# One decoder layer on one core: another order of the lead-up to the first expert matmul, and of the last two blocks' layer norms

## The chip, the cores and the metric

One core of a Trainium2 chip runs the kernel. The metric is the device time of one execution in microseconds (us). The kernel before took 702.76 us, the median of three runs (702.59 to 703.09). One more execution was profiled; all durations of instructions in this document come from profiled executions.

## The reference

x is 128 sequences of 64 tokens of 128 values, in fp32. Three parts follow each other, each added to its input and layer-normed (eps 1e-5, no scale or shift):

```
attention: q, k, v = x W + b, 16 heads of 8; scores = q k / sqrt(8) - slope[head] * key position
           softmax over the 64 keys, values, output projection Wo, bo
experts:   h = relu(proj_in[e] x), o = proj_out[e] h, for all 8 experts (256 hidden each)
           gate[token, e] = sum of the context weights of that token whose index is e (64 of them)
           sum over e of gate * o
FFN:       x W[idx] + b[idx], idx = argmax(log_softmax(logits) + gumbel(u)), one idx for all tokens
```

## The kernel before, in words

The 8192 tokens are 16 blocks of 512 (8 sequences). x is held token-major (4 tiles of 128x128) and feature-major (128x512). The expert weights, x1 (the result of the first layer norm) and the hidden values are split in a high and a low part, and each product takes three matmuls: high by high, low weights by high, high weights by low (L975 to L977 for the hidden values, L995 to L998 for the experts' output). There are 16 chunks of 128 hidden values in a block, one for each slot of a step.

The kernel is a software pipeline of steps t = 0 to 16. Step t has the experts of block t, the attention of block t+1, the scores, maxima and gates of block t+2, the projection of keys and queries of block t+3, and the finish of block t-1: its last expert output, the second layer norm, the FFN and the third layer norm. Each of a step's 16 slots names by hand what each engine does in it (tables such as EXP_AT, MAX_AT, NORM_AT and constants such as X2_SLOT, at the top of the file). Every engine runs its own list in order, and semaphores tie the lists together. Step 15 has no attention left, only the experts of block 15 and the finish of block 14; step 16 only finishes block 15.

What an engine does in a slot, as far as the text needs it:

- TensorE (step at L1079): the three matmuls of the next chunk (hidden, L967), the output of a chunk two slots back (expert_out, L986), transposes (L1004), scores, logits, value products (weigh, L1047) and the FFN matmul at FFN_SLOT (L1133).
- VectorE (L836): relu and gate in one instruction (L853); the low half of the even chunks (low_part, L828); maxima over the scores, one eighth of a block at a time (maximum, L780); the softmax division (normalise, L789); sums and statistics of the layer norms (L819, L825, L868, L885, L912).
- ScalarE (L636): the high half of each chunk (L634), exponentials (L608), and the scaling of all three layer norms (scale_out, L611), four tiles of 128x128 each with ln_rs as scale and ln_shift as bias.
- GpSimd (L528): the low half of the odd chunks (L505), five of the eight gate picks and the tree of adds over them (L476 to L489), x2b = x2 plus FFN bias (L548), and rstd (L464): add eps, negate the mean, power -0.5, their product ln_shift.
- SP issues all DMAs, in program order.

The odd chunks make a round of two slots: VectorE's product (L853), ScalarE's high half (L634), GpSimd's low half (L505), and VectorE's next odd product, which overwrites the buffer.

In a step, block t-1 is finished with x1's sum in slot 2, rstd of the second norm behind it on GpSimd (RSTD1_SLOT 2), scaling in slot 4, transposes in 5, the FFN in 6, sum and statistics in 7, and rstd of the third norm in slot 9 (RSTD2_SLOT); its output is scaled in slot 15.

The lead-up (the functions ramp, L396, L512, L691, L920 and L1185) does what steps -3 to -1 would: it loads and splits the expert weights, computes key and query projections of blocks 0, 1 and 2, all of the attention of block 0, and the maxima of block 1. A projection becomes scores by way of DRAM: k_parts and q_parts are written out and read back as k_stack, q_stack (all heads stacked) and k_heads, q_heads (spread over cleared tiles, L368, L376). The maxima of a block are transposed, split (mh, ml) and sent by DMA to two rows of q_heads (send_max, L388), which the logits wait for. The block's gates go to DRAM and come back broadcast to all partitions (spread_gates, 2 MB). Until the weights are split their raw form lies in the tiles gates[:, 1], hid and ln_x; the eight FFN operators lie in the upper half of gates[:, 1] until the chosen one is masked (choose_ffn, L763) and summed out (sum_ffn, L770). The gates of block 1 are read into that tile, so SP waits in step 0 for SETUP_END, the count of VectorE's last setup instruction. Setup instructions are counted in one semaphore, s_set, and SETUP_BIAS, SETUP_MAX, SETUP_IN, SETUP_OUT and SETUP_END are the counts that others wait for.

In the lead-up TensorE's list is: projections of block 0, its values, projections of block 1, eight scores and the maxima's transposes of block 0, eight logits with the four value products between them, two scores of block 1, transposes of the attention's output, output projection of block 0, values of block 1, keys of block 2, four scores, x1's transposes, queries of block 2, two scores. Then start (L979) issues the first expert matmul once the weights and both projections of block 2 are done. The fourth value product writes over the first region of its bank ps_at, so it waits for the first normalisation (otok_done).

## Time and profile before

| | |
|---|---|
| median of three runs | 702.76 us |
| profiled execution: time, span | 702.94, 701.1 us |
| TensorE busy, of the span | 648.0 us (92%) |
| VectorE | 558.9 us (80%) |
| GpSimd | 529.0 us (75%) |
| ScalarE | 400.7 us (57%) |
| chain that ended last | TensorE 43%, VectorE 32%, GpSimd 11%, issue 10% |
| mean granted TensorE clock | 0.957 |

The time is that of the whole execution; the span goes from the first to the last instruction. The chain is followed back from the last instruction, at each step to what released it. "Issue" is time for which the profile names no cause. DVE is VectorE, ACT ScalarE, POOL GpSimd, PE TensorE. The granted clock is 1.00 at TensorE's upper level and 0.50 at its lower one. In the lines below "[x <-ENGINE tile line]" is the idle time of the engine just ahead of the instruction, and what ended it.

### The profile page before, as it was taken

What the parts mean: (1) busy time and instruction counts of PE and PEld (TensorE: products, weight loads), DVE (VectorE), ACT (ScalarE), POOL (GpSimd) and SP (SyncE); (2) the same over time, 40 slices, a digit from 0 to 9 for tenths busy, and PEclk for the clock granted to TensorE, in tenths of its full rate; (3) what the DMA queues carried; (4) which work ended last, traced back from release to release, by engine and by line L of the source; (5) the groups of instructions that cost most, each with busy time, mean ns of one, the idle gap of its engine ahead of it and who ended that gap; (6) DMA issues with size and microseconds to landing.
All of it is one profiled execution on the core that took longest, in us unless ns stands there. A gap on an engine that the chain in (4) does not pass through costs nothing.

```text
span 701.1 us, 15223 instructions
## 1 busy us (share of the span) xinstructions
PE 648.0 (92%) x5442; PEld 491.7 (70%) x5442; DVE 558.9 (80%) x1237; ACT 400.7 (57%) x750; POOL 529.0 (75%) x616
## 2 busy tenths in 40 slices
PE   4586999999999999999999999999999999999881
PEld 2264677777777878777777778777777778777651
DVE  6847887969879797969879797969878797967752
ACT  3524457483856667483846667483756667484542
POOL 6653758889798878888798878888798878845542
PEclk9557999999999999999999999999999999999995
DMA  6994535244433626244443526244433625021000
GB/s 191 260 253 127 181 104 197 86 137 145 147 144 120 201 90 210 88 132 147 150 145 122 199 90 215 83 147 144 138 144 114 206 91 190 11 94 46 16 15 15
DMA packets 55914, 93.49 MB, mean 133 GB/s; under 512 B 5400, under 2 KB 43160, under 8 KB 53784
## 3 DMA queue, kind: packets, MB, share of 16 engines
q1 hardware_dynamic: 55840, 92.53, 41.0%
q8 instruction: 43, 0.70, 0.4%
q14 instruction: 31, 0.25, 0.1%
HBM read 74.95 MB, written 17.04 MB: 131 GB/s over the span
## 4 chain that ended last, share of the span: by engine, by line
PE 43%; DVE 32%; POOL 11%; issue 10%; ACT 2%; DMA 1%; DVEq 0%; SPq 0%; POOLq 0%; ACTq 0%
DVE hid L853 9%; PE ps_moe L995 6%; DVE hid_l L833 5%; PE ps_moe L998 5%; PE ps_moe L996 4%; DVE o_tok L803 4%; PE ps_hid L975 4%; PE ps_hid L977 4%; POOL hid_l L505 4%; PE ps_hid L976 4%; DVE ln_st L819 3%; POOL ln_rs L470 3%; PE ps_at L1004 3%; DVE smax L785 2%; PE ps_soft L1025 2%
## 5 line engine op out<-in xcount | busy, mean ns | idle before, releaser
L853 DVE SCALAR_TENSOR_TENSOR hid<-ps_hid,gates 128x512 f32<-128x512 f32 x256 | 175.7, 686 | 97.6 <-POOL hid_l L505 72.3
L634 ACT ACTIVATE hid_h<-hid 128x512 fp32r<-128x512 f32 x256 | 160.8, 630 | 160.7 <-DVE hid L853 158.8
L505 POOL TENSOR_TENSOR hid_l<-hid,hid_h 128x512 fp32r<-128x512 f32 x128 | 165.4, 1292 | 82.1 <-ACT hid_h L634 52.5
L995 PE MATMUL ps_moe<-hid_h,wout_h 128*128 128x512 f32 x256 | 115.1, 450 | 0.0
L975 PE MATMUL ps_hid<-x1h,win_h 128*128 128x512 f32 x256 | 109.2, 427 | 5.5 <-issue 4.6
L998 PE MATMUL ps_moe<-hid_l,wout_h 128*128 128x512 f32 x256 | 103.0, 402 | 2.2 <-DVE hid_l L833 1.2
L977 PE MATMUL ps_hid<-x1l,win_h 128*128 128x512 f32 x256 | 101.4, 396 | 0.0
L976 PE MATMUL ps_hid<-x1h,win_l 128*128 128x512 f32 x256 | 101.3, 396 | 0.0
L996 PE MATMUL ps_moe<-hid_h,wout_l 128*128 128x512 f32 x256 | 100.1, 391 | 0.0
L833 DVE TENSOR_TENSOR hid_l<-hid,hid_h 128x512 fp32r<-128x512 f32 x128 | 98.9, 772 | 0.5 <-ACT hid_h L634 0.2
L489 POOL TENSOR_TENSOR picked<-picked 128x1024 f32<-128x1024 f32 (+4 forms) x80 | 86.2, 1077 | 4.7 <-DVE picked L813 0.8
L785 DVE TENSOR_REDUCE smax<-ps_soft 128x8 f32<-128x512 f32 x128 | 83.8, 680 | 2.9 <-PE ps_soft L1025 2.0
L476 POOL TENSOR_SCALAR picked<-ge 128x256 f32<-128x256 int32 x80 | 76.5, 956 | 10.0 <-DMA ge<-in_gate_e 8.7
L608 ACT ACTIVATE probs<-ps_soft 128x512 f32<-128x512 f32 x128 | 70.2, 588 | 8.7 <-PE ps_soft L1042 8.4
L1061 PEld LDWEIGHTS ps_at<-vals,probs 128*64 128x64 f32 x2048 | 68.9, 143 | 8.5 <-issue 8.4
L1061 PE MATMUL ps_at<-vals,probs 128*64 128x18 f32 x2048 | 70.0, 214 | 2.8 <-DVE o_tok L803 2.8
L478 POOL TENSOR_TENSOR picked<-picked,gw 128x256 f32<-128x256 f32 x80 | 62.4, 780 | 6.7
L995 PEld LDWEIGHTS ps_moe<-hid_h,wout_h 128*128 128x128 f32 x256 | 48.0, 188 | 21.2 <-issue 14.2
L998 PEld LDWEIGHTS ps_moe<-hid_l,wout_h 128*128 128x128 f32 x256 | 48.0, 188 | 20.9 <-DVE hid_l L833 8.1
L975 PEld LDWEIGHTS ps_hid<-x1h,win_h 128*128 128x128 f32 x256 | 48.6, 190 | 19.1 <-issue 7.8
L615 ACT ACTIVATE ln_x<-ln_x,ln_shift,ln_rs 128x128 f32<-128x128 f32 x128 | 52.3, 479 | 11.4 <-POOL ln_shift L472 11.4
L467 POOL TENSOR_SCALAR ln_ve<-ln_mv 128x4 f32<-128x4 f32 x48 | 21.0, 438 | 49.8 <-DVE ln_mv L825 48.5
(114 smaller groups left out, 1035.1 us busy)
## 6 DMA issues: line engine op xcount, KB each, us to landing
gates<-gate_dram SPq DMA_DIRECT2D x16, 2048.0 KB, 7.5
k_heads<-k_dram SPq DMA_DIRECT2D x64, 96.0 KB
q_stack<-q_dram SPq DMA_DIRECT2D x16, 384.0 KB, 3.5
k_stack<-k_dram SPq DMA_DIRECT2D x16, 384.0 KB, 3.6
q_heads<-q_dram SPq DMA_DIRECT2D x64, 96.0 KB
xt<-in_x_t SPq DMA_DIRECT2D x16, 256.0 KB, 3.3
k_dram<-k_parts SPq DMA_DIRECT2D x16, 256.0 KB, 2.0
q_dram<-q_parts SPq DMA_DIRECT2D x16, 256.0 KB, 2.0
```

The lines of the kernel that those rows point to most:

```text
L505: nc.gpsimd.tensor_tensor(hid_l[:, c % HB, :], hid[:, c % HB, :], hid_h[:, c % HP, :].bitcast(F32), ALU.subtract).then_inc(low_odd, 1)
L634: nc.scalar.activation(hid_h[:, c % HP, :], hid[:, c % HB, :], ACT.Copy).then_inc(high_done, 1)
L785: nc.vector.tensor_reduce(smax[:, j // 2, 8 * (j % 2):8 * (j % 2) + 8], ps_soft[score_unit(b, j) % 3][:].rearrange("p (h k) -> p h k", k=L ...
L833: nc.vector.tensor_tensor(hid_l[:, c % HB, :], hid[:, c % HB, :], hid_h[:, c % HP, :].bitcast(F32), ALU.subtract).then_inc(low_even, 1)
L853: nc.vector.scalar_tensor_tensor(out=hid[:, c % HB, :], in0=ps_hid[c % 2][:], scalar=0.0, in1=gates[:, s.eu, c // 2, :], op0=ALU.max, op1= ...
L975: nc.tensor.matmul(ps_hid[c % 2][:], win_h[:, w], x1h[:, s.eu, :], start=True, stop=False)
L976: nc.tensor.matmul(ps_hid[c % 2][:], win_l[:, w], x1h[:, s.eu, :], start=False, stop=False)
L977: nc.tensor.matmul(ps_hid[c % 2][:], win_h[:, w], x1l[:, s.eu, :], start=False, stop=True).then_inc(pe_hid, 1)
L995: nc.tensor.matmul(ps_moe[:], wout_h[:, w], hid_h[:, c % HP, :], start=(c == 0), stop=False)
L996: nc.tensor.matmul(ps_moe[:], wout_l[:, w], hid_h[:, c % HP, :], start=False, stop=False)
L998: nc.tensor.matmul(ps_moe[:], wout_h[:, w], hid_l[:, c % HB, :], start=False, stop=(c == NC - 1)).then_inc(pe_moe, 1)
L1061: last = nc.tensor.matmul(ps_at[L * n:L * n + L, at + VH * m:at + VH * (m + 1)], probs[:, j % 2, m, n, :], vals[:, s.au, j, H // 2 * n + m ...
```

## The change

In the lead-up: VectorE does the choice of the FFN operator and three picks before it clears q_heads; SP waits for q_stack's landing before it reads k_stack, loads w_in after the head loads of block 0, sends block 0's maxima before it loads w_out, writes block 1's gate rows before it reads block 1's stacks, and sends block 1's maxima before it reads block 2's; the fourth value product of block 0 and its normalisation use the bank ps_hid[0]; TensorE projects the values of block 1 ahead of block 0's output projection, and has that ahead of block 1's scores; the projections of block 2 use ps_pf and ps_moe and come after three of the scores; x1 of block 0 is scaled by VectorE, a tile at a time (subtract the mean, multiply by rstd), transposed tile by tile, and GpSimd computes rstd without the negated mean ahead of it. TensorE waits for block 2's queries only before the first expert output. In step 0, choose_ffn goes to slots 4 and 5 and sum_ffn to 7 and 9 of VectorE.

At the end: in step 15 the work on block 14 from x2b on is five slots later (x2 itself is scaled three slots later), and in step 16 x2 and the output are scaled by VectorE, tile by tile, with the same rstd as above.

```diff
-SETUP_BIAS, SETUP_MAX, SETUP_IN, SETUP_OUT, SETUP_END = 1, 3, 12, 14, 18
+SETUP_MAX, SETUP_BIAS, SETUP_IN, SETUP_OUT, SETUP_END = 2, 3, 12, 14, 18
...
+        self.lag = 5 if t == NB - 1 else 0
...
                 sp.wait_ge(k_out, 32)
                 heads_k(0, 0)
                 read_q(0, 0)
-                for n in range(2):
-                    load_w(n, w_in)
+                sp.wait_ge(qstack_in, 16)
                 read_k(0, 0)
                 sp.wait_ge(s_zero, 2)
                 heads_q(0, 0)
+                for n in range(2):
+                    load_w(n, w_in)
                 load_gate(1, 1)
+                send_max(0)
                 for n in range(2, 4):
                     load_w(n, w_out)
                 sp.dma_start(xtok[:, 0, :, :], x_tok[0]).then_inc(ld_xtok[0], 16)
-                send_max(0)
                 write_k(1, 1)
                 write_q(1, 1)
                 load_xt(2, 0)
+                write_gates(at(-1))
                 read_k(1, 1)
                 read_q(1, 1)
                 heads_k(1, 1)
-                spread_gates(at(-1))
+                read_gates(at(-1))
+                heads_q(1, 1)
                 sp.dma_start(xtok[:, 1, :, :], x_tok[1]).then_inc(ld_xtok[1], 16)
                 load_gate(2, 0)
-                heads_q(1, 1)
                 sp.dma_start(ff_all[:, :, 0:D], ffn_w).then_inc(s_ffw, 16)
                 sp.dma_start(ff_all[:, :, D:2 * D], ffn_b.broadcast_to([P, NOPS, D])).then_inc(s_ffw, 16)
-                stack_k(2, 0)
-                stack_q(2, 0)
+                write_k(2, 0)
+                write_q(2, 0)
+                send_max(1)
+                read_k(2, 0)
+                read_q(2, 0)
...
-                if s.attend:
+                if s.attend and s.fixed != 0:
...
+            def rstd_first(n, b):
+
+                pool.wait_ge(ln_var[n], b + 1)
+                nc.gpsimd.tensor_scalar(ln_ve[:, n, :], ln_mv[:, n, :, 1], EPS, None, ALU.add).then_inc(ln_eps[n], 1)
+                pool.wait_ge(ln_eps[n], 2 * b + 1)
+                nc.gpsimd.tensor_tensor(ln_rs[:, n, :], ln_ve[:, n, :], minus_half[:], ALU.pow).then_inc(ln_rstd[n], 1)
+                nc.gpsimd.tensor_scalar(ln_nm[:, n, :], ln_mv[:, n, :, 0], -1.0, None, ALU.mult).then_inc(ln_eps[n], 1)
+                pool.wait_ge(ln_eps[n], 2 * b + 2)
+                pool.wait_ge(ln_rstd[n], b + 1)
+                nc.gpsimd.tensor_tensor(ln_shift[:, n, :], ln_nm[:, n, :], ln_rs[:, n, :], ALU.mult).then_inc(ln_shifted[n], 1)
...
-                    for n in range(5):
+                    for n in range(2):
+                        sum_gates(s, n)
+                    if s.attend:
+                        rstd_first(0, 0)
+                    for n in range(2, 5):
                         sum_gates(s, n)
                     last_sum(s)
-                rstd(0, 0)
...
+                        (rstd if s.t < NB else rstd_first)(1, s.fb)
+                    if s.finish and c == X2B_SLOT + s.lag:
+                        if s.t < NB:
+                            pool.wait_ge(ln_out[1], s.fb + 1)
+                        else:
+                            pool.wait_ge(last_tile[0], NT)
...
+                    if s.finish and c == RSTD2_SLOT + s.lag:
+                        (rstd if s.t < NB else rstd_first)(2, s.fb)
...
+                    if s.finish and s.t < NB and c == X2_SLOT + max(s.lag - 2, 0):
                         scale_out(1, s.fb, x2)
-                    if s.finish and c == X2T_SLOT:
+                    if s.finish and c == X2T_SLOT + s.lag:
...
+                    if s.finish and s.t < NB and c == Y_SLOT:
...
                 exps(s, 3)
-                high_parts(wout_h, 3)
+                high_parts(wout_h, 2)
                 for j in range(4, 8):
                     exps(s, j)
+                high_parts(wout_h, 3)
                 out_turned(0)
                 keep_vals(s)
-                high(ps_hid[0], kh, bks, pe_k, k_out, 2, kh_done)
-                scale_out(0, 0, x1[:, 0, :, :])
+                high(ps_pf, kh, bks, pe_k, k_out, 2, kh_done)
+                high(ps_moe, qh, bqs, pe_q, q_out, 2, qh_done)
                 x1_high(0, 0)
-                high(ps_hid[1], qh, bqs, pe_q, q_out, 2, qh_done)
...
+                    if s.finish and c == VAR2_SLOT + s.lag:
...
-                    if s.fixed == 0 and c in (4, 6):
-                        sum_ffn(c // 2 - 2)
+                    if s.fixed == 0 and c in (4, 5, 7, 9):
+                        {4: lambda: choose_ffn(0), 5: lambda: choose_ffn(1), 7: lambda: sum_ffn(0), 9: lambda: sum_ffn(1)}[c]()
...
+                    if s.t == NB and c == X2_SLOT:
+                        scale_last(1, x2)
+                    if s.finish and c == SUM_SLOT + s.lag:
...
+                    if s.finish and c == STAT_SLOT + s.lag:
...
+                    if s.t == NB and c == Y_SLOT:
+                        scale_last(2, y)
...
+            def scale_first():
+
+                dve.wait_ge(ln_rstd[0], 1)
+                for j in range(NT):
+                    nc.vector.tensor_scalar(x1[:, 0, j, :], ln_x[:, 0, j, :], ln_mv[:, 0, j, 0:1], ln_rs[:, 0, j:j + 1],
+                                            ALU.subtract, ALU.mult).then_inc(first_tile if j < NT - 1 else ln_out[0], 1)
+
+            def scale_last(n, dst):
+
+                dve.wait_ge(ln_rstd[n], NB)
+                for j in range(NT):
+                    nc.vector.tensor_scalar(dst[:, j, :], ln_x[:, n, j, :], ln_mv[:, n, j, 0:1], ln_rs[:, n, j:j + 1],
+                                            ALU.subtract, ALU.mult).then_inc(last_tile[n - 1], 1)
...
+                dve.wait_ge(s_rows, 16)
+                dve.wait_ge(s_pick, 1)
+                choose_first()
+                for n in range(PICKV):
+                    pick_expert(at(-2), PICKP + n)
                 nc.vector.memset(q_heads[0:ROWS, :, :, :], 0.0).then_inc(s_zero, 1)
                 low(ps_hid[0], kl, kh, bks, kh_done, 1, kl_done)
                 low(ps_hid[1], ql, qh, bqs, qh_done, 1, ql_done)
-                for n in range(PICKV):
-                    pick_expert(at(-2), PICKP + n)
                 dve.wait_ge(s_rest, 16)
                 dve.wait_ge(s_setp, SETUP_P)
                 bias()
-                choose_first()
...
-                for n in range(2, 4):
-                    low_parts(wout_l, wout_h, n)
+                low_parts(wout_l, wout_h, 2)
                 normalise(s, 0)
-                normalise(s, 1)
-                for j in range(2):
-                    maximum(1, j)
+                dve.wait_ge(otok_done, 1)
+                normalise(s, 1, ps_hid[0])
+                low_parts(wout_l, wout_h, 3)
                 x_sum(0, 0)
                 stats(0, 0)
                 dve.wait_ge(ln_stat[0], 1)
                 variance(0, 0)
-                for j in range(2, 6):
+                for j in range(3):
                     maximum(1, j)
-                low(ps_hid[0], kl, kh, bks, kh_done, 2, kl_done)
-                choose_ffn()
+                scale_first()
+                low(ps_pf, kl, kh, bks, kh_done, 2, kl_done)
+                maximum(1, 3)
                 x1_low(0, 0)
-                for j in range(6, 8):
-                    maximum(1, j)
-                low(ps_hid[1], ql, qh, bqs, qh_done, 2, ql_done)
+                maximum(1, 4)
+                maximum(1, 5)
+                low(ps_moe, ql, qh, bqs, qh_done, 2, ql_done)
+                maximum(1, 6)
+                maximum(1, 7)
...
-                    pe.wait_ge(kl_done, 3)
-                    pe.wait_ge(ql_done, 3)
...
+                        pe.wait_ge(ql_done, 3)
...
+                if j == 3 and s.t >= 0:
...
+                    if s.finish and c == X2T_SLOT + s.lag:
+                        if s.t < NB:
+                            pe.wait_ge(ln_out[1], s.fb + 1)
...
+                        if s.t < NB:
+                            tiles_t(ps_pf, lambda j: x2[:, j, :], pe_x2t)
+                        else:
+                            for j in range(NT):
+                                pe.wait_ge(last_tile[0], j + 1)
+                                last = nc.tensor.transpose(ps_pf[:, P * j:P * (j + 1)], x2[:, j, :], ident)
+                            last.then_inc(pe_x2t, 1)
+                    if s.finish and c == FFN_SLOT + s.lag:
...
-                weigh(s, 3)
-                score(1, 1, 0)
-                score(1, 1, 1)
+                weigh(s, 3, ps_hid[0])
                 pe.wait_ge(otok_done, 2)
                 tiles_t(ps_at, lambda j: o_tok[:, j, :], pe_ot)
+                values(1)
                 project_out(0)
-                values(1)
-                pe.wait_ge(kl_done, 2)
-                keys(2, 0, ps_hid[0])
-                for j in range(2, 6):
+                for j in range(3):
                     score(1, 1, j)
-                pe.wait_ge(ln_out[0], 1)
-                tiles_t(ps_at, lambda j: x1[:, 0, j, :], pe_x1t)
-                pe.wait_ge(ql_done, 2)
-                asks(2, 0, ps_hid[1])
-                score(1, 1, 6)
-                score(1, 1, 7)
+                pe.wait_ge(vals_done, 2)
+                keys(2, 0, ps_pf)
+                pe.wait_ge(rows_done, 1)
+                asks(2, 0, ps_moe)
+                score(1, 1, 3)
+                for j in range(NT):
+                    if j < NT - 1:
+                        pe.wait_ge(first_tile, j + 1)
+                    else:
+                        pe.wait_ge(ln_out[0], 1)
+                    last = nc.tensor.transpose(ps_at[:, P * j:P * (j + 1)], x1[:, 0, j, :], ident)
+                last.then_inc(pe_x1t, 1)
+                for j in range(4, 8):
+                    score(1, 1, j)
```

## Rows read from the trace of the kernel before

**Rows 1.** Stages: us; PE, PEld, DVE, ACT, POOL busy; granted clock; DMA share; GB/s.
```profile
103.30:143.00 39.70, 39.05 (x342) 30.10 (x341) 33.11 (x77) 23.14 (x44) 32.81 (x39) 1.00 0.41 135
62.20:103.30 41.10, 39.15 (x321) 29.37 (x322) 35.47 (x60) 20.15 (x36) 23.52 (x25) 0.93 0.45 148
681.90:701.10 19.20, 3.86 (x17) 2.92 (x16) 3.88 (x18) 4.48 (x10) 4.65 (x9) 0.59 0.07 27
```

**Rows 2.** Chain that ended last, in the lead-up: start us, us, what.
```profile
17.02 2.08 DVE choice L750
...
19.12 4.89 DVE smax L785 x8
...
27.09 3.66 DMA q_heads<-ml
...
40.57 0.47 DVE rden L794
...
42.67 1.92 PE ps_at L1061 x32
...
45.89 1.13 PE ps_at L1004 x4
...
47.69 2.07 PE ps_at L1181 x8
49.76 1.71 PE ps_pf L1169 x8
...
60.16 2.06 issue
```

**Rows 3.** VectorE's timeline, lead-up: start us, us, line, what [idle before].
```profile
10.38 3.47 DVE L924 MEMSET q_heads<- 96x4096 uint32 x1 [0.80 <-issue]
...
14.97 1.61 DVE L813 SCALAR_TENSOR_TENSOR picked<-ge,gw 128x256 f32<-128x256 int32 x3
...
26.34 0.21 DVE L754 TENSOR_SCALAR choice<-choice,pick 128x8 f32<-128x8 f32 x1
...
56.85 2.58 DVE L768 TENSOR_TENSOR gates<-gates,choice 128x1024 f32<-128x1024 f32 x2
...
63.88 0.69 DVE L853 SCALAR_TENSOR_TENSOR hid<-ps_hid,gates 128x512 f32<-128x512 f32 x1 [1.87 <-PE ps_hid L977]
```

**Rows 4.** GpSimd's timeline, lead-up.
```profile
16.73 5.38 POOL L489 TENSOR_TENSOR picked<-picked 128x1024 f32<-128x1024 f32 x5 [0.76 <-DVE picked L813]
```

**Rows 5.** DMA issues of the whole run: KB each, median us to landing.
```profile
gates<-gate_dram SPq DMA_DIRECT2D x16, 2048.0 KB, 7.5
...
gates<-in_ffn_b SPq DMA_DIRECT2D x1, 512.0 KB, 11.4
...
q_heads<-ml SPq DMA_DIRECT2D x16, 16.0 KB, 2.2
```

**Rows 6.** VectorE's timeline, step 0.
```profile
76.83 0.69 DVE L853 SCALAR_TENSOR_TENSOR hid<-ps_hid,gates 128x512 f32<-128x512 f32 x1 [1.83 <-POOL hid_l L505]
...
78.83 2.01 DVE L771 TENSOR_REDUCE ffwb<-gates 128x128 f32<-128x1024 f32 x1
```

**Rows 7.** VectorE's timeline, step 15.
```profile
661.29 0.69 DVE L853 SCALAR_TENSOR_TENSOR hid<-ps_hid,gates 128x512 f32<-128x512 f32 x1 [2.32 <-POOL hid_l L505]
...
672.98 0.69 DVE L853 SCALAR_TENSOR_TENSOR hid<-ps_hid,gates 128x512 f32<-128x512 f32 x1 [2.34 <-POOL hid_l L505]
...
678.65 0.69 DVE L853 SCALAR_TENSOR_TENSOR hid<-ps_hid,gates 128x512 f32<-128x512 f32 x1 [0.76 <-POOL hid_l L505]
```

**Rows 8.** Chain that ended last, step 16.
```profile
684.02 0.88 DVE ln_st L819 x4
...
685.71 0.23 POOL ln_nm L468
...
686.02 1.04 POOL ln_rs L470
...
687.76 1.26 ACT ln_x L615 x3
```

More of the change, by code:

```diff
@@ L242, in decoder_layer @@
         s_setp = sem("s_setp")
-        s_zero = sem("s_zero")
+        s_zero, s_pick = sem("s_zero"), sem("s_pick")
         s_sett = sem("s_sett")
@@ L556, in step @@
                             last_sum(s)
-                    if s.finish and c == RSTD2_SLOT:
-                        rstd(2, s.fb)
+                    if s.finish and c == RSTD2_SLOT + s.lag:
+                        (rstd if s.t < NB else rstd_first)(2, s.fb)
                     if s.attend and c == RSTD0_SLOT:
@@ L665, in step @@
                         out_turned(s.ab)
-                    if s.finish and c == Y_SLOT:
+                    if s.finish and s.t < NB and c == Y_SLOT:
                         scale_out(2, s.fb, y)
@@ L723, in _ @@
         def _(dve):
-            nc.vector.memset(pick[:], 0.0)
+            nc.vector.memset(pick[:], 0.0).then_inc(s_pick, 1)
             nc.vector.memset(k_heads[0:ROWS, :, :, :], 0.0).then_inc(s_zero, 1)
@@ L761, in choose_last, with choose_ffn @@
                 did(nc.vector.tensor_scalar(choice[:, 10, :], iota, pick[:, 4:5], None, ALU.is_equal))
-            def choose_ffn():
+            def choose_ffn(n):
                 dve.wait_ge(s_ffw, 32)
-                for n in range(2):
-                    part = ff_all[:, 4 * n:4 * n + 4, :]
-                    did(nc.vector.tensor_tensor(part, part, choice[:, 10, 4 * n:4 * n + 4].unsqueeze(2).broadcast_to([P, 4, 2 * D]), ALU.mult))
+                part = ff_all[:, 4 * n:4 * n + 4, :]
+                did(nc.vector.tensor_tensor(part, part, choice[:, 10, 4 * n:4 * n + 4].unsqueeze(2).broadcast_to([P, 4, 2 * D]), ALU.mult))
             def sum_ffn(n):
@@ L857, in step @@
                         variance(1, s.fb)
-                    if s.finish and c == VAR2_SLOT:
+                    if s.finish and c == VAR2_SLOT + s.lag:
                         variance(2, s.fb)
@@ L1045, in logit, with weigh @@
                 last.then_inc(pe_logit, 1)
-            def weigh(s, j):
+            def weigh(s, j, bank=ps_at):
                 pe.wait_ge(exp_done, 8 * s.ab + 2 * j + 2)
@@ L1060, in weigh @@
                     for n in range(2):
-                        last = nc.tensor.matmul(ps_at[L * n:L * n + L, at + VH * m:at + VH * (m + 1)], probs[:, j % 2, m, n, :],
+                        last = nc.tensor.matmul(bank[L * n:L * n + L, at + VH * m:at + VH * (m + 1)], probs[:, j % 2, m, n, :],
                                                 vals[:, s.au, j, H // 2 * n + m, :], start=True, stop=True)
```

30 lines of the change are left out of this document (13 added, 17 removed).

## The prediction

> **What bounds the kernel now.** I read the span and granted clock first, then the busy time by stage. In a middle step TensorE is busy for 39.05 of 39.70 us and no other engine passes 33.11 [rows 1]: that part is TensorE's, and the change doesn't touch it. Two stages are nobody's: the 62.2 us ahead of the first expert matmul (60.16+2.06, [rows 2]), and the end, where TensorE is busy for 3.86 of 19.20 us at a mean clock of 0.59 [rows 1]. So for the lead-up and for step 16 I went by the chain of work that ended last: what counts there is each link of the chain, not how full an engine is. Step 15, which has experts but no attention, I read in VectorE's timeline with its idle times [rows 7]. The profiled execution took 702.94 us with a span of 701.1; the median of the runs shown, 702.76, is 0.2 lower.
>
> **The lead-up, part by part.** Times are those of the trace, shifted by what went before.
> (a) The choice of the FFN operator: a subtraction of 8 elements held VectorE for 2.08 us, right ahead of the first maximum at 19.12 [rows 2]. Its like takes 0.21 [rows 3]; GpSimd was in its tree of adds, 5.38 us [rows 4]. The choice and the picks now go ahead of the clearing of q_heads. VectorE's queue after: its two low parts end at 9.6 (the clearing at 10.38 had 0.8 idle before it, [rows 3]), choice 0.5, three picks 1.6, clearing 3.5 [rows 3], two low parts 1.3, bias 0.3. Maxima start at 17.0 and not 19.1: **-2.1**. The head loads of q wait for the clearing, now at 15.2; logits need them only at 27. SP gets a new wait, for q_stack's landing; behind it stand the loads of k_stack, q_heads, w_in and, after the maxima's send, w_out. By my count w_in is there before ScalarE turns to it and w_out in time; if not, ScalarE stands in front of the exponentials (a rival).
> (b) The send of block 0's maxima took 3.66 us to land [rows 2], with weight loads around it; the median of the run is 2.2 [rows 5]. I take 2.4, nearest to the median since w_out now starts behind the send: **-1.2** (bounds 0 and -1.5). The earlier place of block 1's send I put at nothing: it waited for VectorE, not for SP. SP's new wait for the gate rows holds block 1's reads behind it, which have some 10 us of cover.
> (c) The fourth value product gets a bank of its own. It waited for the first normalisation (40.57 to 42.67), took 1.92, and the second normalisation followed to 45.89 [rows 2]: 5.3 us. Now the product lies beside the first normalisation (2.1) and the second (1.3) follows at once, 3.4: **-1.9**.
> (d) Block 1's value projection, 1.71, goes ahead of block 0's output projection. It covers ScalarE's copy (from the transposes' end at 47.02 to 47.69, [rows 2]) but is 1.0 longer: **+1.0**. Sum so far -4.2: the output projection ends at 45.6, not 49.76 [rows 2].
> (e) Then the sum, 0.7, and from the statistics' start to the power's end 2.73 (684.02 to 685.71 plus 1.04, since the negated mean no longer stands between, [rows 8]): 49.1. VectorE has three maxima in front (4.89/8 = 0.61 each, [rows 2]), so it comes to the four tiles at 49.5. No row has a subtract-and-multiply of 128x128: statistics of that size go at 0.22 each (0.88/4), ScalarE's tiles at 0.42 (1.26/3) [rows 8]. I take 0.25, next to VectorE's own row; bounds 0.15 and 0.42. x1 is ready at 50.5. TensorE has three scores (1.6), keys and asks (1.7 each at half clock) and a score (0.5) in its queue: free at 51.1, so TensorE is late next. Transposes 1.1, ScalarE 0.65, VectorE's low half 0.7: x1's low half ends at 53.6, and not at 60.16 [rows 2]. Of these 6.6 us, 2.58 are choose_ffn, gone from VectorE's queue [rows 3].
> (f) TensorE's wait for block 2's ask, 2.06 us [rows 2], moves behind the first expert matmul. VectorE still has four maxima and a low part, 3.1 us, ahead of the first expert product: it starts at 56.7, not 63.88 [rows 3]. Lead-up: **-7.1**.
>
> **Given back in step 0.** choose_ffn now stands in slots 4 and 5 (1.29 each, half of 2.58, [rows 3]); the sums over operators move from slots 4 and 6 to 7 and 9 (2.01 each, [rows 6]). Before, the first sum lay in VectorE's wait for a low half, which left 1.83 idle even so [rows 6]. From there VectorE was the late one, with only tenths to spare. Now just the first choose lies in that cover, and 1.29+2.01+2.01 stand where 2.01 stood: 3.3, less some tenths: **+2.9**. With the cover gone it would be 4.6; if TensorE's 41.10-39.15 of idle [rows 1] took 1.95 of it, 1.0.
> The gates of block 1 wait on SP for the last sum, and the head loads of block 2 and the writes of block 3 are queued behind. I put that at nothing: the sum ends some 8 us before the step does, the gates land in 7.5 [rows 5], and their first user comes 4 us into the next step, which leaves about 5 of cover. From there the steps are TensorE's and pass on what is left: **-4.2**.
>
> **Step 15.** A round of two slots goes VectorE, ScalarE, GpSimd, VectorE. From 672.98 to 678.65 are two rounds, 2.83 each; from 661.29 to 672.98 are three, 11.69 [rows 7], or 3.2 over three such rounds. In them lie x2b and the second rstd on GpSimd ahead of low halves, the sum and statistics on VectorE, and TensorE's wait for x2. Moved five slots on, they leave these rounds: -3.2. They come back near the end: sum and statistics (0.69+0.88) less the 0.76 that VectorE idles in a round [rows 7], +0.8; transposes and FFN matmuls on TensorE and the rstd ahead of the last low half, +0.6. **-1.8** (bounds -3.0 and +0.5). The output of block 14 is scaled later; nobody waits for it.
>
> **Step 16.** Twice: no negated mean, 0.31 (686.02-685.71); and from the power's end at 687.06 to 689.02 (shift, then ScalarE's tiles) it is 1.96 [rows 8], which becomes 1.1: **-1.17** each. Once: the transposes (1.13 at this clock, [rows 2]) follow tile by tile and 0.35 is left: **-0.8**. Together -3.1 (bounds -1.8 and -3.9).
> The Trainium skill (VectorE: DVE Perf Modes, The perf-mode tier table) has fp32 tensor_scalar in SBUF at two elements a cycle; as an estimate from that page a tile would be 0.07 us shorter, and this sum 0.5 lower. No row here shows it.
>
> **Sum:** -4.2-1.8-3.1 = -9.1 on 702.94 gives 693.8; beside the median, 693.7.
>
> **The rivals.**
> Contention (0.15): VectorE is held while GpSimd adds, as the 2.08 against 0.21 shows [rows 2, 3]. The moved works lie beside GpSimd again: the choice beside its picks (0.9), the scale tiles beside the tree's third add, which now follows rstd (0.7), a choose_ffn beside a pick (1.0). +2.6: 696.3. The Trainium skill (GPSIMD Engine Reference, Key points) has this rule, contention with VectorE's two-port modes and two-input instructions, and it speaks against this change; the trace agrees as far as that one pair of rows goes.
> The clock comes up earlier (0.12): step 0 had a mean of 0.93 [rows 1], so half clock for 0.14 x 41.1 = 5.8 us, which costs 2.9. If a busier TensorE keeps it up there, 690.8. Against it: VectorE is the late one soon after.
> The lead-up is lost (0.12): w_out late in front of the exponentials, or a debt in step 0 near 7 us. The end alone stays: 702.76-4.9 = 697.9.
> Slower (0.04): block 1's gates, released at the last sum. Between release and use lie 8+4 = 12 us; the kernel is slower from a landing of 12+9.1+1.4 = 22.5. At the pace of the bias load (11.4 for 512 KB, [rows 5]) 2 MB take 45.6, 33.6 too many: 727.2. Against it: 7.5 is the median, and little else moves then.
> No effect at all (0.02) needs a debt in step 0 of 12, beyond any row.
>
> **How the numbers follow.** The forecast has 0.55. The range, 690.8 to 697.9, goes from the clock case to the end alone, and takes in the bounds of (b), (e), step 0 and the end one at a time; outside lie the slower case, no effect and the tails. 0.2% (1.4 us) is what a measurement of this kernel can tell. Faster 0.93, same 0.03, slower 0.04.
>
> **What would show it.** The first maximum near 17.0; the send landing near 27.5; the fourth value product without a wait; x1's low half done near 53.6; the first expert product near 56.7; step 1's transposes of the maxima 4.2 earlier than 103.3; step 16 at 16.1 us instead of 19.2. It would be wrong with a first product after 60, a wait for gates in step 1, ScalarE waiting for w_out, scale tiles over 0.42, or a step 15 as long as before.

## The result, and the profile after

The changed kernel took 697.14 us, the median of 4 runs (696.23 to 698.91); the kernel before took 702.67 beside it (4 runs, 700.99 to 703.09). The ratio is 0.9945, with a 95% interval of 0.9927 to 0.9962: faster by 5.5 us or 0.55%, where 9.1 was forecast. The profiled execution took 698.91, with a span of 696.9 and a mean granted clock of 0.958; against the profiled one of before (702.94) that is 4.0 less. The median lies 1.8 under the profiled execution, so all parts below are read as differences between two profiled executions.

The transposes of the maxima (`ps_pf<-rest,smax`) open each step on TensorE, which makes them a ruler:

```
us              before   after    difference
step 0 opens     63.64    56.24    -7.40
step 1 opens    103.31    99.82    -3.49
step 2 opens    143.00   143.16    +0.16
step 15 opens   615.09   614.75    -0.34
last copy of the experts' output (ScalarE)
                681.95   680.61    -1.34
end of the span 701.1    696.9     -4.2
```

The lead-up came out 7.4 shorter, step 0 gave 3.9 of it back, and **step 1 gave back the rest, 3.65**. What is left is the end: 1.0 in step 15 and 2.9 in step 16. Of the 7.4, 0.4 is luck: the first load of x landed at 3.90 and not at 4.32 (TensorE's first matmul), ahead of everything that was edited, and over the runs of this document it landed anywhere from 3.90 to 4.64.

The timeline of the changed kernel in the lead-up, VectorE and then TensorE (start us, busy us, line, what, idle before):

```profile
9.26 0.58 DVE L783 TENSOR_SCALAR choice<-rows,pick 128x8 f32<-128x8 f32 x1
...
16.84 4.88 DVE L817 TENSOR_REDUCE smax<-ps_soft 128x8 f32<-128x512 f32 x8
...
45.79 0.69 DVE L962 TENSOR_TENSOR ln_x<-ps_at,xtok 128x512 f32<-128x512 f32 x1 [1.76 <-issue]
...
49.49 1.80 DVE L944 TENSOR_SCALAR x<-ln_x,ln_mv,ln_rs 128x128 f32<-128x128 f32 x4
...
52.46 0.68 DVE L967 TENSOR_TENSOR x1l<-ps_at,x1h 128x512 fp32r<-128x512 f32 x1
...
56.11 0.68 DVE L885 SCALAR_TENSOR_TENSOR hid<-ps_hid,gates 128x512 f32<-128x512 f32 x1
```

```profile
28.13 0.85 PE L1095 MATMUL ps_soft<-q_heads,k_stack 101*64 101x256 f16 x6 [5.34 <-DMA q_heads<-ml]
...
37.62 1.87 PE L1114 MATMUL ps_hid<-vals,probs 128*64 128x18 f32 x32
...
43.78 1.91 PE L1241 MATMUL ps_at<-rest,o_t 128*128 128x128 f32 x8
```

The choice takes 0.58, away from GpSimd's tree (which now begins at 15.15); the first maximum starts at 16.84; the fourth value product has no bracket, so it waited for nothing; the output projection ends at 45.7; the first expert product comes at 56.11, and in the kernel before at 63.88 [rows 3]. One row is out of line: four scale tiles in 1.80 us, 0.45 each.

The chain of waits in steps 0 and 1 of the changed kernel (start us, us, what):

```profile
79.03 1.85 DVE ffwb L803
...
85.96 1.82 DVE ffwb L803
87.80 0.33 SPq L395
...
90.21 0.40 SPq L355
90.65 8.29 DMA k_dram<-k_parts
...
99.84 3.97 DMA q_dram<-q_parts
...
104.20 1.41 SPq L402
105.65 3.30 DMA q_heads<-ml
109.00 1.49 PE ps_soft L1095 x12
```

Read it from the bottom: the logits of step 1 (109.00) wait for block 2's maxima, whose send waits on SP for the landing of block 3's queries, and this for that of block 3's keys. The keys' write took 8.29 us to land. The median of that transfer over the run is 2.0:

```profile
gates<-gate_dram SPq DMA_DIRECT2D x16, 2048.0 KB, 7.8
...
k_dram<-k_parts SPq DMA_DIRECT2D x16, 256.0 KB, 2.0
```

It was issued 2.4 us behind the read of block 1's gates, 2048 KB, which SP held until VectorE's last sum over the operators had ended (87.80). In the kernel before, that read went out at 80.87 and the key write at 91.73, behind it by 10.9:

```profile
80.87 0.33 SPq L386 DMA_DIRECT2D gates<-gate_dram  x1
...
91.73 0.34 SPq L352 DMA_DIRECT2D k_dram<-k_parts  x1
```

Between the two stand four reads of 96 KB each into `q_heads`, in both kernels.

VectorE in step 0, TensorE in the same step, and then two windows (columns as in [rows 1]), all of the changed kernel:

```profile
70.11 0.69 DVE L885 SCALAR_TENSOR_TENSOR hid<-ps_hid,gates 128x512 f32<-128x512 f32 x1 [3.28 <-POOL hid_l L533]
```

```profile
83.38 0.65 PE L1057 MATMUL ps_at<-rest,o_tok 128*128 128x128 f32 x4 [3.42 <-DVE o_tok L835]
```

```profile
84.80:88.20 3.40, 3.40 (x19) 2.87 (x19) 3.37 (x4) 0.63 (x1) 0.00 (x0) 0.50 0.00 0
108.70:112.10 3.40, 3.10 (x19) 2.12 (x19) 0.42 (x2) 1.57 (x3) 3.07 (x6) 0.50 0.87 243
```

After each of the two idle times (3.42 here; 2.88 ahead of 109.00) the granted clock stands at 0.50, the level of 1.2 GHz, for 3.4 us. The kernel before had 1.38 of idle at the first of these places and its clock was 1.00 from 83 to 92.

Both kernels also have an earlier stretch at 0.50 that runs across the opening of step 0: 60.7 to 67.5 in the kernel before, of which 3.9 us lie in step 0, and 54.1 to 60.9 in the changed kernel, of which 4.7 us do.

Step 15 of the changed kernel, VectorE and then GpSimd:

```profile
669.79 0.69 DVE L885 SCALAR_TENSOR_TENSOR hid<-ps_hid,gates 128x512 f32<-128x512 f32 x1 [0.45 <-POOL hid_l L533]
...
673.50 0.69 DVE L885 SCALAR_TENSOR_TENSOR hid<-ps_hid,gates 128x512 f32<-128x512 f32 x1
...
676.34 0.69 DVE L885 SCALAR_TENSOR_TENSOR hid<-ps_hid,gates 128x512 f32<-128x512 f32 x1 [0.44 <-POOL hid_l L533]
```

```profile
676.32 0.23 POOL L495 TENSOR_SCALAR ln_ve<-ln_mv 128x4 f32<-128x4 f32 x1
...
676.94 1.58 POOL L498 TENSOR_TENSOR ln_rs<-ln_ve,minus_half 128x4 f32<-128x4 f32 x1
...
678.75 1.27 POOL L533 TENSOR_TENSOR hid_l<-hid,hid_h 128x512 fp32r<-128x512 f32 x1
```

Rounds of two slots are 2.83 long, and the one with the sum and the statistics 3.71 (669.79 to 673.50). Behind them the rstd stands on GpSimd ahead of the last low half. In the chain of step 16, what answers to [rows 8]:

```profile
684.37 1.05 POOL ln_rs L486
685.44 0.36 DVE ln_x L951
...
685.93 1.17 PE ps_pf L1186 x4
```

From the power's end to the first transpose 0.5 us go by, and TensorE follows VectorE tile by tile.

### The profile page after: what moved, and what is told of

The parts are those of the page before. It is cut to its first block, busy times and chain, and to the rows that moved or that the text cites. A ratio compares the mean times of both kernels' runs of the same rounds, so it can differ in the third digit from the quotient of the medians.

```text
span 696.9 us, 15227 instructions
## 1 busy us (share of the span) xinstructions
PE 650.5 (93%) x5442; PEld 493.9 (71%) x5442; DVE 561.0 (80%) x1249; ACT 395.5 (57%) x738; POOL 531.5 (76%) x616
## 4 chain that ended last, share of the span: by engine, by line
PE 42%; DVE 29%; POOL 10%; issue 9%; DMA 3%; SPq 1%; ACT 1%; DVEq 0%; POOLq 0%; ACTq 0%
DVE hid L885 8%; PE ps_moe L1048 6%; PE ps_moe L1051 5%; DVE hid_l L865 5%; PE ps_moe L1049 5%; PE ps_hid L1029 4%; PE ps_hid L1031 4%; PE ps_hid L1030 4%; DVE o_tok L835 4%; POOL hid_l L533 3%; DVE ln_st L851 3%; PE ps_soft L1078 2%; PE ps_at L1057 2%; DVE smax L817 2%; POOL ln_rs L498 2%
## 5 line engine op out<-in xcount | busy, mean ns | idle before, releaser
L1114 PEld LDWEIGHTS ps_at<-vals,probs 128*64 128x64 f32 x2016 | 67.1, 142 | 6.1 <-issue 5.1
L1114 PE MATMUL ps_at<-vals,probs 128*64 128x18 f32 x2016 | 68.1, 213 | 0.5 <-DVE o_tok L835 0.5
L1031 PEld LDWEIGHTS ps_hid<-x1l,win_h 128*128 128x128 f32 x256 | 48.8, 191 | 11.4
L1049 PEld LDWEIGHTS ps_moe<-hid_h,wout_l 128*128 128x128 f32 x256 | 48.3, 189 | 9.4 <-issue 3.1
```

The lines of the kernel that those rows point to most:

```text
L1031: nc.tensor.matmul(ps_hid[c % 2][:], win_h[:, w], x1l[:, s.eu, :], start=False, stop=True).then_inc(pe_hid, 1)
L1049: nc.tensor.matmul(ps_moe[:], wout_l[:, w], hid_h[:, c % HP, :], start=False, stop=False)
L1114: last = nc.tensor.matmul(bank[L * n:L * n + L, at + VH * m:at + VH * (m + 1)], probs[:, j % 2, m, n, :], vals[:, s.au, j, H // 2 * n + m, ...
```

## The experiments

The first four ran on one chip, beside a kernel before of 700.93 (median of 19 runs), the last four on another, beside 702.55. Ratios are against these.

**1. The end alone (tail_only).** Edit: the lead-up, step 0 and the setup counts of before, with the new steps 15 and 16.

> The lead-up of before, with the end of the change (the five slots of lag in step 15, VectorE's tile scaling and the shorter rstd in step 16). Theory 1 (in the profiled execution of the change the lead-up's gain was gone by step 2, and only the end was left): 698.6, that is 4.1 below before: step 15 shorter by about 1, step 16 by 2.9. My prediction's terms were -1.8 and -3.1, so 697.9. Rival (the end depends on what the lead-up left behind, for example the phase of the clock): more than 1 us away from both.

Measured: 698.36 us (10 runs, 696.63 to 699.90), ratio 0.9961 (0.9948 to 0.9973). From the opening of step 15 to the span's end its profile has 82.7 us, the changed kernel 82.2 and the kernel before 86.1. So the end is worth some 3.4 to 3.9 in the profiled executions. The medians say 2.6 against the kernel before on the same chip (1.9 to 3.6 by the interval), where 4.1 was expected. Either way it is a large part of the 5.5 that the whole change brings.

**2. The lead-up alone (lead_only).** Edit: the reverse, with the end of before.

> The lead-up and step 0 of the change, with the end of before. Theory 1: the first expert product comes 7.8 earlier, step 1's transposes of the maxima 3.5 earlier, step 2's not earlier at all; total 702.5 to 703, no gain. Rival (what is lost in steps 0 and 1 differs from run to run, since the three faster executions of the change lie 1.2 to 2.7 below the profiled one): 700 to 701.5.

Measured: 703.02 us (10 runs, 699.12 to 708.70), ratio 1.0032 (1.0004 to 1.0061): by itself the shorter lead-up makes the kernel slower, by some 2 us, where the theory had no gain and the rival a small one. The lead-up was as short as in the changed kernel (34.04 us from the first transposes to the second), step 0 took 42.80, and step 1 50.39 where 39.69 is normal. The chain of waits in step 1:

```profile
89.94 8.05 DMA k_dram<-k_parts
...
98.89 5.43 DMA q_dram<-q_parts
...
105.26 5.34 DMA q_heads<-ml
...
110.65 1.49 PE ps_soft L1085 x12
```

The window 110.1 to 123.8 of the same profile:

```profile
110.10:123.80 13.70, 13.15 (x106) 10.44 (x107) 1.81 (x3) 6.80 (x14) 4.15 (x5) 0.50 0.53 182
```

This profiled execution is the slowest of the ten. The same three transfers took 18.8 us and not 15.6; TensorE idled for 5.37 and then ran for 13.7 at the lower clock. Over its ten runs the mean clock went from 0.958 (699.12) to 0.949 (706.72): the spread goes with the clock. Why the stretch is 3.4 in one and 13.7 in the other stays open.

**3. The key write ahead of the gates (k_first).** In step 0 alone (`write_gates` and `read_gates` are what `spread_gates` does):

```
                 if s.fixed == 0:
                     write_gates(s)
+                    write_k(s.qb, s.qu)
                     read_gates(s)
...
                 if s.project:
                     heads_q(s.pb, s.pu)
+                if s.fixed == 0:
+                    read_k(s.qb, s.qu)
+                    stack_q(s.qb, s.qu)
```

> The change, with one thing moved on SP's queue in step 0: the write of block 3's key parts is issued ahead of the 2 MB read of block 1's gates, so that it doesn't wait behind them (8.3 us to land in the change, 2.0 in the median of before). VectorE's work is untouched. Theory 2 (the queue behind the gates costs the 3.65 us of step 1: late key write, late query write, late send of block 2's maxima, and TensorE waits 2.9 for them and then runs at its lower clock): the send of the maxima leaves at about 102.5 and not 104.2, the wait ahead of step 1's logits falls under 1, step 1 is back near 39.8, total 3 below the change, near 694. Rival A (step 1 is late because VectorE still is, from step 0): step 1 stays at 43. Rival B (the query write now waits behind the gates in place of the key write): half of it is left, 695.5.

Measured: 696.35 us (4 runs, 695.50 to 696.80), ratio 0.9930 (0.9910 to 0.9951). SP's queue:

```profile
88.42 0.33 SPq L355 DMA_DIRECT2D k_dram<-k_parts  x1
...
89.72 0.32 SPq L395 DMA_DIRECT2D gates<-gate_dram  x1
...
91.84 0.38 SPq L360 DMA_DIRECT2D k_stack<-k_dram  x1
...
102.75 0.59 SPq L402 DMA_DIRECT2D q_heads<-ml  x1
```

The keys are back by 91.84, 7.1 us sooner than in the changed kernel. The maxima's send is issued at 102.75 and not 105.65, TensorE waits 0.72 for it and not 2.88 (0.62 in the kernel before), and step 1 takes 39.78 and not 43.34; step 0 took 42.87, near what it took without this edit (43.58, and 42.80 in lead_only). One transfer in another place on the queue takes the 3.6 away, in the traces. This shows that the late key write is the cause of the loss in step 1 of the profiled execution. Rival B did happen on the queue: the write of the queries, now behind the gates, took 6.0 us to land (95.55 to 101.54). It cost little, since the maxima were ready only then. The total of 694 did not come: 696.35 is 1.1 less than the changed kernel by the ratios, and their intervals overlap. The profiled execution of the changed kernel is its slowest, so the others may have lost less in step 1; only profiled executions can be read by step. The edit moves the write ahead of the four small reads into `q_heads` as well, and so does experiment 4 by distance; no run tells them from the gates, which are 2048 KB against their 384.

**4. The FFN operators early (ffn_early).** Their two loads stand right behind those of w_out. Both choices go into VectorE's free time ahead of the first normalisation, one sum behind the low half of w_out, and the other into slot 4.

```
-                    if s.fixed == 0 and c in (4, 5, 7, 9):
-                        {4: lambda: choose_ffn(0), ...}[c]()
+                    if s.fixed == 0 and c == 4:
+                        sum_ffn(1)
...
                 low_parts(wout_l, wout_h, 2)
+                choose_ffn(0)
+                choose_ffn(1)
                 normalise(s, 0)
...
                 low_parts(wout_l, wout_h, 3)
+                sum_ffn(0)
```

> The change, with the FFN operators loaded right behind w_out, their masking put in VectorE's idle time ahead of the first normalisation, the first sum ahead of x's sum and the second sum in slot 4 of step 0, where VectorE waits anyway. The gates of block 1 are then released some 15 us earlier. Theory 3 (both losses come from this work: 3.9 in step 0 from VectorE, 3.65 in step 1 from the gates' late release): step 0 near 40, step 1 near 39.8, 6 to 7 below the change, near 690.5 to 691. Rival C (VectorE is late in step 0 anyway): step 0 stays above 42, total near 693.5. Rival D (the 1 MB of loads is in the way in the lead-up): the first normalisation or the second block's scores come later, the first expert product after 58.

Measured: 689.82 us (4 runs, 687.96 to 690.28), ratio 0.9834 (0.9810 to 0.9857). SP's queue in step 0, and a window from 3.5 us into step 0 to the end of step 15:

```profile
71.68 0.33 SPq L395 DMA_DIRECT2D gates<-gate_dram  x1
...
81.37 0.34 SPq L355 DMA_DIRECT2D k_dram<-k_parts  x1
```

```profile
60.20:671.60 611.40, 602.06 (x5130) 460.72 (x5128) 506.92 (x1147) 370.69 (x698) 486.51 (x558) 1.00 0.40 130
```

The first expert product came at 56.52 (56.11 in the changed kernel); step 0 took 36.19 and not 43.58, step 1 39.36. The gates and the keys are 10 us apart again, and the clock stays at 1.00 throughout. With VectorE free, the lead-up's gain is kept: by the ratios 7.8 us below the changed kernel, where 6 to 7 were expected. In step 0 another 3.5 comes on top (36.19 against 39.67 in the kernel before). It has two parts. TensorE idles for 0.28 us in this step and not for 1.93: 1.65. And the kernel before had the lower clock for the first 3.9 us of its step 0, while this one had it only until 50.5, ahead of the step: 3.9 us at half pace are 1.95 of work. The second part belongs to the profiled execution, the fastest of the four (687.96, mean clock 0.967); the other three (689.40 to 690.28) had mean clocks of 0.960 and 0.961.

**5. The last rstd behind the last low half (early_tail).** On top of ffn_early:

```
-                    if s.finish and c == RSTD2_SLOT + s.lag:
+                    if s.finish and s.t != NB - 1 and c == RSTD2_SLOT + s.lag:
...
                         low_part(s, c)
+                    if s.t == NB - 1 and c == NC - 1:
+                        rstd(2, s.fb)
...
+                    if s.t == NB and c == 0:
+                        scale_out(2, NB - 2, y)
```

> The kernel of ffn_early, with the second rstd of step 15 placed on GpSimd behind the last low half instead of ahead of it, and the scaling of block 14's output on ScalarE moved from the end of step 15 to behind the first copy of step 16. Theory: in the changed kernel ScalarE's last high part ends at 677.69, GpSimd's last low half starts only at 678.75 because the rstd (676.32 to 678.80, its power alone 1.58) stands in front, and TensorE waits 1.42 us for it at 680.07. With the rstd behind, the low half starts as soon as the high part is there: 1.05 us earlier, and all of step 16 follows it, 1.05 less against ffn_early (median 689.82, profiled 687.96): near 688.8 at the median, its profile near 686.9. The five-slot move would then be worth about 2.0 and not 0.95. Rival: another engine is the late one there (VectorE's product at 676.34 and ScalarE's part set TensorE's pace), and the last expert matmul moves by 0.3 or less. A second rival: the scaling of 1.65 us and the rstd of 2.3 us, now inside step 16, delay its first copy or its first rstd by as much, and nothing is gained.

Measured: 688.17 us (4 runs, 687.71 to 688.43), ratio 0.9796 (0.9781 to 0.9810); early_k_first, which ran beside it and has the time of ffn_early, 0.9818 (0.9804 to 0.9833). GpSimd and ScalarE in its timeline:

```profile
667.44 1.28 POOL L533 TENSOR_TENSOR hid_l<-hid,hid_h 128x512 fp32r<-128x512 f32 x1 [1.54 <-ACT hid_h L670]
...
668.81 0.23 POOL L495 TENSOR_SCALAR ln_ve<-ln_mv 128x4 f32<-128x4 f32 x1
...
669.32 0.60 ACT L682 ACTIVATE turned<-ps_moe 128x512 f32<-128x512 f32 x1 [1.95 <-PE ps_moe L1058]
```

From the opening of step 15 to the copy (669.32) it is 64.89 us; in ffn_early and in the changed kernel 65.86. The theory holds in the traces with 0.97 us. The two medians say 1.7 with intervals that overlap a little, so the size is the traces'.

**6. Key write first, with early FFN (early_k_first).** Experiment 3's edit on ffn_early.

> The kernel of ffn_early, with SP issuing block 3's key write ahead of the read of block 1's gates in step 0, as in k_first. Theory: in ffn_early the gates are read from 71.68 on and the key write is issued at 81.37, 10 us later, and it lands in about 2 us; the gates' read is over by then, so the order on SP means nothing: the same time as ffn_early within 0.5 us (689.3 to 690.3 at the median) and steps 0 and 1 as there (36.2 and 39.4). That would say that the 3.65 us of step 1 came from the two standing back to back, which the late sum caused. Rival: the order is worth something of its own; then the key write lands still earlier, and step 1 gets shorter by 0.5 us or more. Against this kernel: the read of the gates now stands behind the wait for block 3's keys (81.4 instead of 71.7) and has 19 us left until its first use at about 101; if it is late, TensorE waits in step 1 and the time goes up.

Measured: 689.92 us (4 runs, 688.58 to 690.46), ratio 0.9818 (0.9804 to 0.9833); step 0 36.21, step 1 40.08. The total is that of ffn_early, as the theory had it. Step 1 is 0.7 longer than there: the write of the queries now stands 5.4 us behind the read of the gates (issued at 82.66) and takes 6.3 us to land, and TensorE waits 1.04 us for block 2's maxima.

```profile
88.48 0.43 SPq L341 DMA_DIRECT2D q_dram<-q_parts  x1
94.75 0.32 SPq L345 DMA_DIRECT2D q_stack<-q_dram  x1
```

The order by itself brings nothing; what counts is how close a small transfer stands behind the big one (8.3 us to land at 2.4 us behind it, 6.0 and 6.3 at 5.4, 2.0 at 10).

**7. GpSimd kept quiet beside the scale tiles (quiet).** The changed kernel with one line more:

```
                         rstd_first(0, 0)
+                        pool.wait_ge(ln_out[0], 1)
                     for n in range(2, 5):
```

> The changed kernel, with one wait more: GpSimd begins the last three sums of its tree (1.74 us), after the rstd of the lead-up, only when VectorE has scaled its four tiles of x1. Theory of contention: in the changed kernel the four tiles took 1.80 us beside these sums, and 1.11 in step 16, where GpSimd has nothing but two small operations beside them. With the sums held back the four take 1.1 to 1.2, the last transpose ends 0.6 to 0.75 us earlier, and x1's low half ends at 51.8 instead of 53.14 minus at most 0.7, so 52.4 to 52.6; the first expert product comes at 55.4 to 55.7 instead of 56.11. Of that next to nothing is left in the median, since VectorE gives it back in step 0: 696.3 to 697.3. Rival: the tiles are slow here for a reason of their own (the first use of these operands, the matmuls beside them): they stay at 1.7 to 1.8 with GpSimd idle, and the first product stays at 56.1.

Measured: 699.78 us (5 runs, 699.19 to 702.53), ratio 0.9967 (0.9945 to 0.9989). Its VectorE:

```profile
49.66 1.10 DVE L945 TENSOR_SCALAR x<-ln_x,ln_mv,ln_rs 128x128 f32<-128x128 f32 x4
...
55.59 0.68 DVE L886 SCALAR_TENSOR_TENSOR hid<-ps_hid,gates 128x512 f32<-128x512 f32 x1
```

The tiles went from 1.80 to 1.10 with no other edit: that is contention, shown. From the tiles' start to the first product it is 5.93 us and not 6.62, so 0.7 is gained there, as the theory had it. The total did not follow: 699.78, where 696.3 to 697.3 was expected. Step 0 took 44.66 and not 43.58. TensorE's idle time in it was 3.75 and not 3.42, and the lower clock then lasted 6.8 us (81.5 to 88.3) and not 3.4. By the ratios the kernel is 1.5 us slower than the changed one, with intervals that overlap a little.

**8. The output projection first (proj_first).** Part (d) undone in the changed kernel:

```
-                values(1)
                 project_out(0)
+                values(1)
```

> The changed kernel, with block 0's output projection ahead of block 1's value projection again, as before the change: part (d) alone undone. The prediction put (d) at 1.0 us. Theory 1, the order costs nothing: TensorE is the late one at the transposes of x1. With the projection first, the sum on VectorE starts at 44.95 instead of 45.79, but the three scores, keys and asks of TensorE start 0.9 later and are over at 50.7 instead of 49.9, so that the transposes end at 51.5 to 51.9, as in the changed kernel (51.67), and the first expert product stays within 0.3 of 56.11. Rival, the order costs its 1.0: everything from the sum on moves by 0.8, the transposes end at 50.8 and the first product comes at 55.3. The median moves by less than 0.7 in either case, since step 0 gives back what the lead-up gains.

Measured: 698.15 us (4 runs, 697.06 to 699.15), ratio 0.9943 (0.9925 to 0.9960). Its lead-up (VectorE's sum, TensorE's transposes of x1, VectorE's first product) began 0.5 us later than the changed kernel's (first transposes at 22.28 and not 21.77):

```profile
45.69 0.69 DVE L962 TENSOR_TENSOR ln_x<-ps_at,xtok 128x512 f32<-128x512 f32 x1 [1.10 <-issue]
...
51.39 0.74 PE L1291 MATMUL ps_at<-rest,x 128*128 128x128 f32 x4
...
56.56 0.67 DVE L885 SCALAR_TENSOR_TENSOR hid<-ps_hid,gates 128x512 f32<-128x512 f32 x1
```

From the first transposes to the first product 34.28 us, against 34.34. The sum was 0.6 sooner, and TensorE, with its scores, keys and queries pushed back, took it away: the order costs nothing.

The same run separates the clock from the wait in step 1. The key write took as long as in the changed kernel (90.41 to 98.96) and TensorE waited as long, but its clock did not fall (the window is most of step 1):

```profile
108.77 0.85 PE L1095 MATMUL ps_soft<-q_heads,k_stack 101*64 101x256 f16 x12 [2.94 <-DMA q_heads<-ml]
```

```profile
99.60:120.00 20.40, 17.46 (x197) 14.05 (x196) 12.52 (x28) 13.22 (x25) 15.24 (x18) 1.00 0.64 197
```

Step 1 took 41.98 here, 43.34 in the changed kernel and 39.69 before. So of the 3.65 the wait costs 2.3 and the clock that fell behind it 1.4.

## Why the prediction was right in direction and wrong in size

**Right: the lead-up.** Forecast -7.1, measured -7.4 at step 0's opening and -7.8 at the first product (56.11, forecast 56.7). Counted from TensorE's first matmul, which leaves out the luck of the first load, they are 7.0 and 7.35. The steps (a) and (c) hold: the first maximum at 16.84 (17.0), the value product without a wait, the projection's end at 45.7 (45.6). Step (b) brought 0.4 and not 1.2: the send took 3.3 and not 2.4, and the landing came at 28.13 (27.5). Step (d) put +1.0 on a reordering that costs nothing (experiment 8), because in (e) TensorE was late next, as that step said. The projection still ended on time, since 0.4 of the first load, 0.2 in (c) and 0.35 in (d) made up for 0.8 in (b) and 0.2 in (a); that is luck. In (e) a tile of 0.25 was 0.45, outside its bounds, for the reason of the contention rival (experiment 7); without GpSimd beside it, it was 0.28. The Trainium skill (GPSIMD Engine Reference, Key points) has this contention for VectorE's two-port modes, and the trace agrees: 1.80 against 1.10. That rival priced it at 2.6 in the end; on the first product the tiles are worth 0.7.

**Wrong: "I put that at nothing".** This is the step that failed. The working saw that the sums come late, that SP waits for them with the gates of block 1, and that the writes of block 3 are queued behind. It then gave the cover of the gates' own user only. The gates were indeed in time (the last sum ended 12 us before the step did, not 8); the write behind them was not. Once the read of 2048 KB and the write stand 2.4 us apart and not 10.9, the write lands in 8.3 us and not 2.0 (at 98.9; the read itself took 8.3 and landed at 96.1), and behind it on SP wait the queries, their landing of 4.0, and block 2's maxima. TensorE waited 2.88 us for these. That cost 3.65 in step 1 (experiment 3 shows it by moving the write ahead, experiment 4 by moving the read away), 2.3 as a wait and 1.4 by the clock that fell behind the wait (experiment 8). The Trainium skill (DMA: Bandwidth & Descriptors, Two DMAs through the same engine are not ordered) says that within one queue of one DMA engine descriptors start in order; the trace agrees, with 8.3 us behind the gates and 2.0 apart from them. It is the same place as in the slower rival, but by another mechanism: the rival had the gates late for their user, at 45.6 us for a landing that took 8.3.

**Undersized: the give-back in step 0.** Forecast +2.9, measured +3.9. VectorE was the late one, as said, and the sum of 1.29 and 2.01s held (1.21, 1.92, 1.89). From the end of VectorE's wait for the low half (70.11; 76.83 before) to the end of the step it is 3.2 more than before, 0.3 over the forecast. The other 0.7 lies ahead of that, where TensorE sets the pace: 13.87 us and not 13.19 (GpSimd's low half waits 3.88 us there for TensorE). Three runs with the same work in step 0 say what it is. In lead_only, k_first and proj_first only 2.7 to 3.2 us of the lower clock that runs across the opening lie in step 0, and not 4.7; that stretch takes 12.94, 12.94 and 13.15, and the step 42.80, 42.87 and 42.84. The forecast had no term for this clock; the clock stood only in a rival. All four have the 3.4 us at the lower level behind the idle time of 3.4, so that fall does not tell them apart. What it costs alone no run shows. The wait for the low half still had 3.28 us free behind the first choice (the 3.28 in the row above), which the second choice of 1.22, placed one slot later, did not use. The clock rival (690.8) had the sign the wrong way round for this kernel, and the right one for the profiled execution of ffn_early.

**The end.** Step 16: forecast -3.1, measured -2.9. Its tiles took 1.11 for four, 0.28 each, next to the 0.25 taken; the 0.07 less that the prediction worked out from the tier table of the Trainium skill (VectorE: DVE Perf Modes, The perf-mode tier table) did not show. Step 15: forecast -1.8, measured -1.0. The return on the sum and statistics was 0.9 (3.71 against 2.83; forecast 0.8). The other return, rstd on GpSimd ahead of the last low half, was put at 0.6 together with the transposes; the rstd alone is 1.05, as its power took 1.58 and not 1.04 beside VectorE's product and low part. Experiment 5 takes it back. These two account for some 0.55 of the 0.8 that is missing; the rest was not traced.

**The sum.** Forecast -4.2-1.8-3.1 = -9.1; by the profile +0.2 at step 2, -0.5 over the thirteen steps after it, -1.0 and -2.9, which is -4.2. At the median 5.5 of the 9.1 came, so 3.6 are missing there; in the profile it is 4.9. Missing are 3.65 in step 1, 1.0 in step 0, 0.8 in step 15 and 0.2 in step 16, less 0.3 that the lead-up and 0.5 that the steps between brought more. The rival "the lead-up is lost" named 697.9, near the measured time, but by w_out or by a debt of 7 in step 0 alone; ScalarE never waited for w_out.

## What to carry to other kernels

A queue that issues in order passes lateness on twice: by its waits, and by what then travels together. When a wait on it moves, look not at the user of that transfer alone but at each small transfer issued behind it, and ask how far it stands from the big one. A lead-up shortened ahead of a stage that another engine bounds turns into idle time there; it is kept only if that engine's one-off work is taken out of the stage too, and here the free place for it lay earlier, in VectorE's wait for the exponentials. And an idle time of TensorE can cost more than itself: in step 1 a wait of 2.9 us cost 2.3 where the clock stayed up and 3.65 where it fell.

The best kernel of these runs is early_tail, at 0.9796 of the kernel before.

## What was not expected of the hardware

A write of 384 KB in two parts, issued 2.4 us behind a read of 2048 KB, landed in 8.3 us (8.05 in lead_only) and not 2.0; one issued 5.4 us behind it landed in 6.0 and 6.3. The granted clock fell to 0.50 for 3.4 us after idle times of 3.42, 2.88 and 2.40, for 6.8 after one of 3.75, and for 13.7 after one of 5.37; after one of 2.94 (proj_first) it did not fall. A power of 128x4 took 1.58 us on GpSimd beside VectorE's product and low half, and 1.04 in early_tail, where VectorE was idle; a scale tile of 128x128 on VectorE 0.45 beside GpSimd's adds and 0.28 without them.
